# Experts fetched in five paced transfers, and four normalisations, three conversions and a weight scaling put elsewhere

### What is the reference?

```python
def _layernorm(x, axis=-1, eps=1e-05):
    m = jnp.mean(x, axis=axis, keepdims=True)
    v = jnp.var(x, axis=axis, keepdims=True)
    return (x - m) / jnp.sqrt(v + eps)
...
    x = x + jnp.tanh(g_xattn[0]) * _L0_xattn_ref(_layernorm(x, axis=-1), ctx_1024, ctx_1024, L0_xattn_Wq, ...)
    x = x + jnp.tanh(g_ffn[0]) * _L0_ffn_ref(_layernorm(x, axis=-1), L0_ffn_wg1, ..., L0_ffn_We, L0_ffn_be)
    x = x + jnp.tanh(g_xattn[1]) * _L1_xattn_ref(_layernorm(x, axis=-1), ctx_1024, ctx_1024, L1_xattn_Wq, ...)
    x = x + jnp.tanh(g_ffn[1]) * _L1_ffn_ref(_layernorm(x, axis=-1), L1_ffn_k0, L1_ffn_k1, L1_ffn_k2, ...)
    return x
```

### What was edited?

The experts come in five transfers of one group each, each issued when two, four, six, eight or ten of the sixteen maxima products are done, and the transfer of the network's bits waits for twelve. The normalisations (1, 1), (2, 1), (3, 0) and (3, 1) (block, half) are computed on ScalarE as `X * rstd + shift`; VectorE writes the negated mean and GpSimd multiplies it with the inverse deviation to give `shift`. Group 1 of the experts is converted during the attention on both engines. The sign of the network's first weights is multiplied in on ScalarE instead of GpSimd, and GpSimd makes their differences later. On VectorE one piece of `mix` and `mlp_input_low(1)` change places in the order.

```diff
 NEG = -1e30
+SCALED = ((1, 1), (2, 1), (3, 0), (3, 1))
 SCALE1 = 32.0
...
         X = sb("X", [T, NB, D]); XB = sb("XB", [T, NB, D])
-        stats = sb("stats", [T, NB, 6]); mv = sb("mv", [T, NB, 2]); veps = sb("veps", [T, NB]); halfneg = sb("halfneg", [T, NB]); rstd = sb("rstd", [T, NB])
+        stats = sb("stats", [T, NB, 6]); mv = sb("mv", [T, NB, 2]); veps = sb("veps", [T, NB]); halfneg = sb("halfneg", [T, NB]); rstd = sb("rstd", [T, NB]); shift = sb("shift", [T, NB]); negmean = sb("negmean", [T, NB])
         xn = sb("xn", [T, NB, D]); xnT = sb("xnT", [D, W])
...
         S = {n: ctx.enter_context(nc.semaphore(n)) for n in (
...
                 stack(Qst, 1, QS, LOW, hcols(h), f"q_stacked{h}")
-            sp.dma_start(We[:, :, :].rearrange("d e n -> d (e n)"), a["We"]).then_inc(S["we_in"], 16)
+
+            def experts(k, maxima):
+                span = slice(EQ * k, EQ * k + EQ)
+                sp.wait_ge(S["max_ps"], maxima)
+                sp.dma_start(We[:, span, :].rearrange("d e n -> d (e n)"), a["We"][:, EQ * D * k:EQ * D * (k + 1)])\
+                    .then_inc(S[f"we_in{k}"], 16)
+
+            experts(CONVERTED[0], 2)
+            experts(CONVERTED[1], 4)
             sp.wait_ge(S["v1_hi"], 1)
             stack(Vst, 0, VS, HIGH, slice(0, W), "v_stacked")
+            experts(CONVERTED[2], 6)
             stack(Vst, 1, VS, HIGH, slice(0, W), "v_stacked")
+            experts(CONVERTED[3], 8)
             sp.wait_ge(S["v1_lo"], 1)
             stack(Vst, 2, VS, LOW, slice(0, W), "v_stacked")
+            experts(CONVERTED[4], 10)
+            sp.wait_ge(S["max_ps"], 12)
             sp.dma_start(kbits[:, :], a["kbits"]).then_inc(S["kbits_in"], 16)
...
+            def normalise(layer, h):
+                act.wait_ge(S["ln_shift"], SCALED.index((layer, h)) + 1)
+                for b in seqs(h):
+                    last = A.activation(xn[:, b, :], X[:, b, :], ACT.Identity, bias=shift[:, b:b + 1], scale=rstd[:, b:b + 1])
+                last.then_inc(S["scaled"], 1)
+
             def queries_high(h):
...
-                if k == CONVERTED[0]:
-                    act.wait_ge(S["we_in"], 16)
+                act.wait_ge(S[f"we_in{k}"], 16)
                 span = slice(EQ * k, EQ * k + EQ)
...
                 act.dma_start(Qst[2:128:ROWS, :, hcols(h)], QS[:, HIGH, hcols(h)]).then_inc(S[f"q1_stacked{h}"], 16)
+
+            def mlp_first_weights():
+                act.wait_ge(S["sign_doubled"], 1)
+                act.wait_ge(S["w0_differences"], 1)
+                A.activation(w0[:, :], w0[:, :], ACT.Copy, scale=sg[:, 2:3]).then_inc(S["w0_ready"], 1)
...
             maxima_placed(3)
+            experts_high(1)
             exponentials(3, 0)
...
             load_table(ACT.Exp, 2)
-            experts_high(1)
+            experts_high(4)
             gate_exp(0)
             load_table(ACT.Gelu, 3)
-            experts_high(4)
+            experts_high(2)
             scaled_products(0, 0, 0)
...
             scaled_products(0, 0, 1)
-            experts_high(2)
+            normalise(1, 1)
             mixture_input(1)
...
             mlp_hidden_weights()
+            mlp_first_weights()
             linear_scores(0, 0)
             linear_scores(0, 1)
+            normalise(2, 1)
             linear_scores(1, 0)
...
             linear_scores(2, 0)
+            normalise(3, 0)
             linear_scores(2, 1)
...
             relu_high(u1h, 0, 0, L1, "l1_ps", "u1_hi")
+            normalise(3, 1)
             mlp_input(1)
...
                 g.tensor_tensor(rstd[:, half], veps[:, half], halfneg[:, half], ALU.pow).then_inc(S["ln_rstd"], 1)
+                if (layer, h) in SCALED:
+                    pool.wait_ge(S["ln_rstd"], 2 * layer + h + 1)
+                    pool.wait_ge(S["ln_mean"], SCALED.index((layer, h)) + 1)
+                    g.tensor_tensor(shift[:, half], negmean[:, half], rstd[:, half], ALU.mult).then_inc(S["ln_shift"], 1)
...
                 pool.wait_ge(S["kbits_in"], 16)
-                g.tensor_scalar(sg[:, 2:3], sg[:, 0:1], 2.0, None, ALU.mult)
+                pool.wait_ge(S["normed"], HALVES + 2)
+                g.tensor_scalar(sg[:, 2:3], sg[:, 0:1], 2.0, None, ALU.mult).then_inc(S["sign_doubled"], 1)
                 g.tensor_copy(w0[:, :], k0[:, 0, :])
                 step(g.tensor_copy(k0b[:, :], k0[:, 1, :]))
-                step(g.tensor_tensor(w0[:, :], w0[:, :], k0b[:, :], ALU.subtract))
-                g.tensor_scalar(w0[:, :], w0[:, :], sg[:, 2:3], None, ALU.mult).then_inc(S["w0_ready"], 1)
+                g.tensor_tensor(w0[:, :], w0[:, :], k0b[:, :], ALU.subtract).then_inc(S["w0_differences"], 1)
...
             inverse_deviation(1, 1)
+            inverse_deviation(2, 0)
             mlp_first_weights()
-            inverse_deviation(2, 0)
             denominators(0)
...
                 v.tensor_scalar_add(veps[:, half], mv[:, half, 1], EPS).then_inc(S["ln_var"], 1)
+                if (layer, h) in SCALED:
+                    v.tensor_scalar_mul(negmean[:, half], mv[:, half, 0], -1.0).then_inc(S["ln_mean"], 1)
...
             rest_prepared()
+            experts_low(1)
             mixture_input_low(0)
...
             moments(1, 1)
-            experts_low(1)
             mix(0, 0, 3)
-            normalise(1, 1)
             experts_low(4)
-            mix(0, 3, 6)
+            mix(0, 3, 5)
             experts_low(2)
-            mix(0, 6, 9)
+            mix(0, 5, 9)
             mixture_input_low(1)
...
             linear_scores(0, 0)
-            normalise(2, 1)
             linear_scores(0, 1)
...
             linear_scores(2, 0)
-            normalise(3, 0)
             linear_scores(2, 1)
...
             relu_low(u1l, u1h, 0, 0, L1, "u1_hi", "u1_lo")
-            normalise(3, 1)
+            mlp_input_low(1)
             relu_low(u1l, u1h, 0, 1, L1, "u1_hi", "u1_lo")
-            mlp_input_low(1)
             relu_low(u0l, u0h, 1, 0, L0, "u0_hi", "u0_lo")
...
-                pe.wait_ge(S["normed"], 2 * layer + h + 1)
+                if (layer, h) in SCALED:
+                    pe.wait_ge(S["scaled"], SCALED.index((layer, h)) + 1)
+                else:
+                    pe.wait_ge(S["normed"], 2 * layer + h + 1 - sum(x < (layer, h) for x in SCALED))
                 if layer == 0 and h == 0:
...
                 for b in seqs(h):
...
```

More of the change, by code:

```diff
@@ L155, in build @@
         S = {n: ctx.enter_context(nc.semaphore(n)) for n in (
-            "still_ready mask_in x_in0 x_in1 ctx_in0 ctx_in1 wkq_in wvo_in wb_in row_in wg2_in we_in kbits_in out_done "
+            "still_ready mask_in x_in0 x_in1 ctx_in0 ctx_in1 wkq_in wvo_in wb_in row_in wg2_in we_in0 we_in1 we_in2 we_in3 we_in4 kbits_in out_done "
             "dve_step pool_step act_step "
             "triangles_ready clear_v clear_k ones_ready pads_ready casts_ready rank_ready "
-            "k_ps k_hi k_lo k_stacked0 k_stacked1 q_stacked0 q_stacked1 v_stacked q1_stacked0 q1_stacked1 v_ps v_ready ln_var ln_rstd normed xT_ps xT_ready q_ready_w q_ps q_hi q_lo "
+            "k_ps k_hi k_lo k_stacked0 k_stacked1 q_stacked0 q_stacked1 v_stacked q1_stacked0 q1_stacked1 v_ps v_ready ln_var ln_rstd ln_mean ln_shift normed scaled xT_ps xT_ready q_ready_w q_ps q_hi q_lo "
             "bo_ps bv_rep bo_ready wo_ready tanh_done xb_ready "
@@ L163, in build @@
             "x2_full x1_ready x2_hi x2_lo hid_ps hid_ready log_ps log_shift log_exp gates_ready gT_ps gT_ready bias_ps "
-            "we_high we_low mixv_ps mixa_ps x2_ready xb1_ready rest_ready mlp_f w0_ready w1_ready w2_ready "
+            "we_high we_low mixv_ps mixa_ps x2_ready xb1_ready rest_ready mlp_f sign_doubled w0_differences w0_ready w1_ready w2_ready "
             "q1_ps q1_min q1_exp q1_phi q1_hi q1_lo den_ready linv_ps lina_ps lin_masked "
```

### What did one profiled run look like?

One profiled execution on the slowest core, in us unless ns is written; L12 is line 12 of the kernel. 1 busy time (PEld: TensorE's weight loads), 2 busy tenths in 40 slices (PEclk: granted clock), 3 DMA queues, 4 the chain that ended last, 5 costly groups with the idle time before them and its releaser, 6 DMA issues.

```text
span 112.9 us, 2696 instructions; the slowest of 8 cores (107.9 to 112.9 us)
## 1 busy us (share of the span) xinstructions
PE 91.6 (81%) x1036; PEld 57.9 (51%) x1039; DVE 80.2 (71%) x226; ACT 54.1 (48%) x124; POOL 41.4 (37%) x93
## 2 busy tenths in 40 slices
PE   4987978794999999955999799976795389985970
PEld 1434633463576775413556445862652157854860
DVE  4338078892959976999949999898928978543541
ACT  0653232754547698981495576565311353024320
POOL 7976524444409940059400020337306522020000
PEclk9999999999679999999999999999769958999999
DMA  1986216893000000000000000020002000000001
GB/s 60 207 250 206 75 46 147 214 329 114 0 6 0 3 9 0 0 0 0 6 0 0 0 0 0 0 73 6 0 0 69 1 6 0 6 0 0 32 15 46
DMA packets 4904, 5.43 MB, mean 48 GB/s; under 512 B 604, under 2 KB 4444, under 8 KB 4764
## 3 DMA queue, kind: packets, MB, share of 16 engines
q1 hardware_dynamic: 3788, 4.07, 12.9%
q10 hardware_dynamic: 1104, 1.20, 3.9%
HBM read 3.43 MB, written 0.26 MB: 33 GB/s over the span
## 4 chain that ended last, share of the span: by engine, by line
PE 42%; DVE 33%; DMA 6%; issue 6%; ACT 4%; POOL 4%; SPq 1%
DVE X L755 7%; DMA WA<-in_wa 6%; PE P L1053 5%; DVE xn L618 5%; DVE negmax L666 3%; PE P L1166 3%; PE S L1197 3%; PE S L999 2%; PE M L948 2%; POOL EX L509 2%; DVE WL L687 2%; DVE u1l L815 2%; DVE stats L607 2%; PE M L1061 2%; PE M L1197 2%
## 5 line engine op out<-in xcount | busy, mean ns | idle before, releaser
L473 POOL TENSOR_TENSOR rstd<-veps,halfneg 128x2 f32<-128x2 f32 x8 | 6.0, 750 | 29.5 <-DVE veps L613 29.5
L666 DVE TENSOR_REDUCE negmax<-S 128x4 f16<-128x512 f32 x16 | 10.3, 691 | 7.7 <-PE S L1004 7.7
L509 POOL TENSOR_SCALAR_AFFINE_SELECT EX<-EX 128x512 f32<-128x512 f32 x16 | 10.2, 663 | 10.5 <-ACT EX L303 10.4
L303 ACT ACTIVATE EX<-S 128x512 f32<-128x512 f32 x16 | 8.7, 595 | 7.0 <-PE S L1031 7.0
L755 DVE SCALAR_TENSOR_TENSOR X<-S,gates,X 128x128 f32<-128x128 f32 x32 | 10.1, 343 | 1.7 <-PE S L1083 1.5
L339 ACT ACTIVATE MIX<-S,gates 128x128 f32<-128x128 f32 x32 | 9.0, 366 | 2.3 <-DVE gates L733 1.8
L1123 PEld LDWEIGHTS P<-MIX,idf 128*128 128x128 f32 x64 | 7.8, 191 | 2.3 <-ACT MIX L339 1.1
L1123 PE MATMUL P<-MIX,idf 128*128 128x128 f32 x64 | 8.4, 280 | 0.6 <-ACT MIX L339 0.6
L618 DVE TENSOR_SCALAR xn<-X,mv,rstd 128x128 f32<-128x128 f32 x16 | 7.1, 484 | 1.7 <-POOL rstd L473 1.6
L368 ACT COPY EX<-S 128x512 f32<-128x512 f32 x8 | 4.4, 588 | 6.5 <-PE S L1152 6.5
L1053 PE MATMUL P<-EX,Vpad 128*32 128x128 f32 x128 | 7.1, 297 | 0.1
(11 more groups left out here) (219 smaller groups left out, 216.7 us busy)
## 6 DMA issues: line engine op xcount, KB each, us to landing
We<-in_We SPq DMA_DIRECT2D x1, 1280.0 KB, 9.9
Qst<-QS SPq DMA_DIRECT2D x8, 64.0 KB, 1.9
kbits<-in_kbits SPq DMA_DIRECT2D x1, 448.0 KB, 8.2
WB<-in_wb ACTq DMA_DIRECT2D x1, 400.0 KB, 7.0
Kst<-KS SPq DMA_DIRECT2D x6, 64.0 KB, 2.5
Vst<-VS SPq DMA_DIRECT2D x3, 128.0 KB, 7.6
X<-in_x SPq DMA_DIRECT2D x2, 128.0 KB, 4.9
ctxT<-in_ctxT ACTq DMA_DIRECT2D x2, 128.0 KB, 3.6
```

Of the source, the lines that this page charges most:

```text
L303: A.activation(EX[n % (2 * PLACES)][:, :, :].rearrange("s q t -> s (q t)"), AB[i % 2][:, :], ACT.Exp)\
L509: g.affine_select(out=ex[:, :, :], in_=ex[:, :, :], compare_op=ALU.is_ge, fill=0.0, base=0, pattern=[[0, QUADS], [1, T]], channel_multipli ...
L666: vb.later(v.tensor_reduce(negmax[:, b % 2, :, i, MAXROW], VB[i % 2][:, :].rearrange("t (q s) -> t q s", q=QUADS), AX.X, ALU.max, negate=T ...
```

### What were the times without the change?

| what | before |
|---|---|
| time, median of 3 runs | 113.6 us (112.88 to 113.96) |
| the profiled execution's own time | 114.61 us |
| its span on the slowest core (core 6) | 112.9 us |
| spans of cores 0 to 7 | 107.9, 111.5, 111.5, 110.7, 110.3, 110.2, 112.9, 112.7 us |
| mean granted TensorE clock of cores 0 to 7 | 1.000, 0.962, 0.963, 0.953, 0.969, 0.964, 0.955, 0.938 |
| busy on core 6 | PE 91.6, VectorE 80.2, ScalarE 54.1, GpSimd 41.4 us |
| share of the chain that ended last | PE 42%, DVE 33%, DMA 6%, issue 6%, ACT 4%, POOL 4% |

### What was expected?

VectorE was taken to bound the kernel where the change acts, with ScalarE partly idle. Gains of 1.6 + 1.0 + 0 + 1.2 + 0.7 = 4.5 us took 113.6 to 109.1 us, range 106.8 to 111.8 us.

### What happened to the run time?

Change in run time: -6.4%.

The changed kernel takes 106.53 us (median of 4 runs, 105.61 to 107.76) against 113.78 us for the kernel before in the same session (112.88 to 115.03). The ratio is 0.936, with a 95% interval of 0.925 to 0.947: 7.25 us at the medians, and a little under the low end of the range that was given. The two profiled executions lie further apart than the medians: 114.61 and 105.61 us, spans of 112.9 and 103.9 us.

What follows compares the result with a forecast made beforehand.

Steps and rivals of the forecast that it cites:

- the new transfers were put at 0: Experts' and network bits' transfers: needed far later than they land, so a gain of 0 us.
- the expert stage at 1.6 us: Between gates and ScalarE's products: first conversion (0.69 us) and normalisation (0.91 us) leave VectorE's path, gaining 1.6 us.
- a row of 1.57 us: Expert stage, VectorE's chain between gates and ScalarE's products: read as two more conversions, 1.57 us, after the normalisation.
- Taking normalisation (2, 1) off VectorE: Linear attention: VectorE's masked products come at once instead of after 1.24 us; less the longer way, gain 1.0 us.
- the normalisation (3, 0): Linear attention: the longer way over the engines costs about what it saves, gain 0.
- The last network: Normalisation (3, 1), 0.52 us, and the input's low part, 0.34 us, stop waiting behind VectorE's rectified products; together 1.2 us.
- The extra hop over GpSimd: At each of four normalisations: the hops VectorE, GpSimd, ScalarE cost up to 0.75 us more.
- the way to a slower kernel: Hops at four normalisations and a clock lowered longer on one core give back all, ending at 114.5 us.
- The clock term: Shorter waits of TensorE should let the granted clock fall less often, adding 0.7 us of gain.

### Why the prediction fell short

The direction was right, the size was not: 4.5 us were forecast and the medians moved 7.25 us, to 106.53 us, just below the range of 106.8 to 111.8 us. The measured gain is the sum of several parts. By stages, as means over the 8 cores of the profiles before and after, the span to the last addition fell by 8.19 us: 2.56 us in the softmax attention, most of it from the paced transfers (alone in the kernel before they took 2.02 us off this stage); 2.45 us in the expert stage, of which about 1.4 us come from GpSimd's work leaving it and 0.95 us from the conversions and the normalisation moved off VectorE; 1.00 us at normalisation (2, 1); 1.37 us from normalisation (3, 1) to the end; and 0.57 us more behind (2, 1), with the granted clock. The largest thing left out of the forecast was the first: a stop of TensorE that the paced transfers removed.

**The step that failed: the new transfers were put at 0.** The prediction reasoned that the experts land long before they are used. But the transfer of 1280 KB delayed something else. In the profile before, TensorE stopped in mid-sequence on every one of the 8 cores, between 24.6 and 25.2 us, for 0.7 to 2.4 us, with nothing in the profile to wait for. It stopped at the same place, behind the fifth of eight like products, where the program has no wait. A block of 16 KB on the DMA queue of kind "instruction" began to arrive on all eight cores 2.3 to 3.0 us before TensorE went on (taking the stretch of 0.1 us in which its packet starts), for instance at 24.4 us with work resumed at 26.98 us on core 6, and at 24.7 us with 27.32 us on core 1. In the changed kernel that block starts between 17.0 and 22.2 us and no core stops. The end of the packet says more. Over all 64 cores of the eight kernels profiled, 24 stopped there, and each of them went on 1.23 to 1.59 us after its packet had ended, whether the stop had lasted 0.38 or 2.57 us; on the 40 that did not stop, the packet had ended at least 1.35 us before that product began. So what TensorE waited for was this block: it had run out of instructions. The DMA engines, with the experts' transfer under way, were meanwhile 88 to 97% busy, in stretches of 2 us from 18 to 26 us on core 6 of the kernel before. With the old transfers alone put back into the changed kernel, the time rose from a ratio of 0.936 to 0.967 of the kernel before; three of its cores stopped for 2.1 to 2.6 us and ended at 105.8 to 107.4 us, and the five that did not ended at 102.5 to 104.2 us. The paced transfers alone, in the kernel before, removed all the stops of their profiled execution and gave a ratio of 0.987 (0.979 to 0.995). Splitting the transfer without pacing it left stops of 1.8 to 2.3 us on three cores, so the smaller rows alone do not help. In all, 21 of 32 cores stopped in the four profiles without pacing, for up to 2.57 us, and 3 of 32 in the four with it, for up to 0.65 us.

In the queue's rows of the DMA view (queue, kind: packets, MB, share of 16 engines), the block of core 6 starts in 24.0 to 24.5 us before and in 20.0 to 20.5 us after; 11.9% of 16 engines over 0.5 us make a packet of 0.95 us:

```profile
q8 instruction: 1, 0.02, 11.9%
```

```profile
q8 instruction: 1, 0.02, 14.1%
```

The Trainium skill, "Advanced Engine Details and Errata", section "ISA Cache", states that instructions are cached in lines of 16 KB, which are 256 instructions. This case's profile agrees as far as it goes: the instruction queue moved 8 packets in 0.13 MB, 16 KB each, and TensorE has 1036 products and 1039 weight loads, 8.1 times 256.

The row was there to be read: the chain before shows "issue" of 1.82 us in the middle of a group, and behind it products at 1.87 us that take 1.01 us otherwise, with a granted clock of 0.72 (between the two levels of 1.2 and 2.4 GHz) from 28 to 34 us. I saw the stop, asked only when the experts are needed, and left it out.

**The second step that failed: the expert stage at 1.6 us.** It measured 2.45 us, or 2.34 us by the median of the cores. The prediction read a row of 1.57 us as two conversions that stay. It was one conversion, which takes 0.69 us elsewhere in the same timeline, stretched to 1.64 us, and the normalisation ahead of it was stretched from 0.59 to 0.99 us. Both ran while GpSimd prepared the network's first weights. The change moves that preparation to a time behind the mixture's first half, which the prediction did not count at all. With the conversions, the normalisation and the order of the sums put back but GpSimd's work left late, the stage took 14.78 us (median of the cores) against 13.83 us in the changed kernel and 16.17 us before: 0.95 us for what the prediction had counted as 1.6 us, and 1.4 us for what it had not counted.

The Trainium skill, "SBUF — State Buffer", section "SBUF: two separate sides", states that VectorE and GpSimd share a pair of ports under an exclusive lock, which a VectorE operation with two inputs in SBUF needs when GpSimd reads SBUF too. The trace agrees: the conversion has two such inputs, began at 51.93 us inside GpSimd's subtraction (51.77 to 53.02 us), and ended at 53.57 us, 0.55 us after it.

**Steps that held.** Taking normalisation (2, 1) off VectorE was put at 1.0 us and measured 1.00 us; with it alone put back, the transpose came 1.04 us later. For the normalisation (3, 0), 0 was forecast and 0.07 us measured. The last network was put at 1.2 us, of which the two rows that the prediction names, 0.52 and 0.34 us, give 0.86 us. It measured 0.19 + 1.18 = 1.37 us as the mean of the cores and 0.97 us as the median. The difference is the clock's: on two cores of the kernel before, that stage took 1.6 us longer than on the other six, with a granted clock of 0.86 and 0.84 in it. The extra hop over GpSimd, which the way to a slower kernel priced at up to 0.75 us, costs 0.20 us.

**The clock term** of 0.7 us was of the right kind, but no row gave its size. Behind (2, 1) alone the mean gain was 0.57 us. With that normalisation alone put back on VectorE, TensorE idled 1.69 us there on one core and the 32 products behind took 1.94 us instead of 1.08 us, at a granted clock of 0.50, the lower of its two levels. Three of the eight cores idled 1.30 to 1.68 us at the same place and their products were not slower, so the idle time alone does not say on which core the clock falls. The clock is the reason that one microsecond of VectorE's time can be worth up to 2.9 us on a core (the stage up to the transposes and the one behind it took 8.38 us instead of 5.52 us), and that cores differ.

**What stays open.** When the block of instructions was asked for is not in the profile, so whether it stood in a queue behind data or was slowed on its way cannot be said. With the same transfers in the changed kernel, three of eight cores stopped: there the block started at 24.4 to 25.1 us on those three and at 16.3 to 22.6 us on the other five. Why it starts so differently is not settled. A single transfer that is only issued later was not run. The pacing leaves little room: in two experiments that kept it, with parts of the engines' work put back, one or two cores still stopped for 0.38 to 0.65 us. The parts do not add up exactly: the transfers alone gave 1.3% and the rest without them 3.3%, together less than the 6.4% measured, though the intervals of about 1% each way nearly allow it.

### What carries over to other kernels?

A stop marked as waiting for nothing, in the middle of a group of like instructions and at the same instruction on every core, was here a late block of instructions: look when the instruction queue's packets arrive and which large transfer runs then, and spread that transfer out even where its data is early. A row that is longer than its siblings of the same operation and shape (here 1.64 us instead of 0.69 us) is to be explained before it enters a sum: look what the other engines do beside it, here GpSimd beside VectorE. And a wait of TensorE is priced with what the granted clock does behind it, core by core.

### What did the runs show of the hardware that I had not expected?

TensorE resumed 1.23 to 1.59 us after a 16 KB packet of instructions had ended, on each of the 24 cores that had stopped, and that packet started at 17.0 to 22.2 us in the changed kernel against 23.1 to 24.7 us in the kernel before. Beside one GpSimd operation of 1.25 us, a VectorE operation took 1.64 us instead of 0.69 us. A tiny product of 128x2 on GpSimd took 0.20 us where the power on the same shape took 0.70 us.
